# Where two layer norms stand in a pipelined cross-attention loop: the next inputs' statistics at the end of the batch in front, the finished rows' normalisation in the middle of the third step

### Which function is being tuned?

```python
x = _layernorm(x + self_attention(x, ...))                    # x1
# cross-attention, for each of 16 batches; x1 are the "latents"
xn, ln_lat = layer_norm(ctx, g1, b1), layer_norm(x1, g2, b2)
q  = ln_lat @ Wq
kv = concatenate([xn, ln_lat], axis=1) @ Wkv                  # 512 keys
weight = softmax(masked(q * scale @ (k * scale).T))           # 16 heads, 256 x 512
out = (weight @ v) @ Wout
x = _layernorm(x1 + out)                                      # x2
# experts
logits = x2 @ Wr + br                                         # 8 experts, the best 2 of each token
```

### What does the change do?

In VectorE's program `input_stats` leaves step 0 of the batch in which its result is used and comes last in step 7 of the batch in front (behind `v_part(V0, 3, 0)`); the first batch's is made ahead of the loop. `x2_of` leaves step 1 and comes in step 2 behind `part(0)`. TensorE's transpose of x2 and ScalarE's copy of it move in step 2 from ahead of the quad's transposes to behind them, between the second and the third projection. X2T becomes fill 8, and the projections in front of it fills 6 and 7.

```diff
-    CT, LT, X2T, LOGITS, PREFIX, NONE = 4, 5, 6, 10, 13, 25
-    KQ = (7, 8, 9, 11, 12, 14, 15, 16, 17, 19, 21, 22)
+    CT, LT, X2T, LOGITS, PREFIX, NONE = 4, 5, 8, 10, 13, 25
+    KQ = (6, 7, 9, 11, 12, 14, 15, 16, 17, 19, 21, 22)
...
 # scalar
-            before_ = {0: [v_part(V1, 0, 1)], 2: [take_x2_t]}
-            after_ = {0: [v_part(V1, 2, 1)], 1: [take_context, take_latents], 2: [part(0), part(1), part(2)],
+            before_ = {0: [v_part(V1, 0, 1)]}
+            after_ = {0: [v_part(V1, 2, 1)], 1: [take_context, take_latents], 2: [part(0), take_x2_t, part(1), part(2)],
...
-            one_pass(B - 1, before_, {0: [v_part(V1, 2, 1)], 3: [gate_margin]}, False)
+            one_pass(B - 1, before_, {0: [v_part(V1, 2, 1)], 2: [take_x2_t], 3: [gate_margin]}, False)
...
 # vector
-            steps = {0: [input_stats, v_part(V1, 1, 1), input_normalised], 1: [v_part(V1, 3, 1), residual_sum, x2_of],
-                     2: [part(0), part(1), part(2)], 3: [best_two, part(3), part(4)], 4: [list_places, part(5), part(6)],
-                     5: [part(7), part(8)], 6: [part(9), v_part(V0, 1, 0), part(10), spread_mask], 7: [part(11), v_part(V0, 3, 0)]}
-            last = {0: [v_part(V1, 1, 1)], 1: [v_part(V1, 3, 1), residual_sum, x2_of], 3: [best_two], 4: [list_places]}
+            def next_input_stats(b):
+                input_stats(b + 1)
+
+            steps = {0: [v_part(V1, 1, 1), input_normalised], 1: [v_part(V1, 3, 1), residual_sum],
+                     2: [part(0), x2_of, part(1), part(2)], 3: [best_two, part(3), part(4)], 4: [list_places, part(5), part(6)],
+                     5: [part(7), part(8)], 6: [part(9), v_part(V0, 1, 0), part(10), spread_mask], 7: [part(11), v_part(V0, 3, 0), next_input_stats]}
+            last = {0: [v_part(V1, 1, 1)], 1: [v_part(V1, 3, 1), residual_sum], 2: [x2_of], 3: [best_two], 4: [list_places]}
...
             dve.wait_ge(weights_split, N_WEIGHTS + 1)
+            input_stats(0)
             probabilities_of(0, 0)
...
 # tensor
-            before_ = {0: [second[0]], 1: [second[3]], 2: [x2_transposed, kq[0]], 3: [logits, kq[3]], 4: [prefixes, kq[5]],
+            before_ = {0: [second[0]], 1: [second[3]], 2: [kq[0]], 3: [logits, kq[3]], 4: [prefixes, kq[5]],
                        5: [kq[7]], 6: [kq[9]], 7: [kq[11]]}
-            after_ = {0: [second[1], second[2]], 1: [context_transposed, latents_transposed], 2: [kq[1], kq[2]], 3: [kq[4]],
+            after_ = {0: [second[1], second[2]], 1: [context_transposed, latents_transposed], 2: [kq[1], x2_transposed, kq[2]], 3: [kq[4]],
                       4: [kq[6]], 5: [kq[8], first[0]], 6: [first[1], kq[10]], 7: [first[2], first[3]]}
...
-            one_pass(B - 1, {0: [second[0]], 1: [second[3]], 2: [x2_transposed], 3: [logits], 4: [prefixes]},
-                     {0: [second[1], second[2]], 1: [skips((CT, LT))], 2: [skips(KQ[0:3])], 3: [skips(KQ[3:5])],
+            one_pass(B - 1, {0: [second[0]], 1: [second[3]], 3: [logits], 4: [prefixes]},
+                     {0: [second[1], second[2]], 1: [skips((CT, LT))], 2: [skips(KQ[0:2]), x2_transposed, skips(KQ[2:3])], 3: [skips(KQ[3:5])],
                       4: [skips(range(PREFIX + 1, FILLS))]}, False)
```

### What does the profiler show before the change?

The page is one execution under the profiler, slowest core; times in us unless marked ns, Lnnn a source line. Parts: engine busy times, 40 slices in busy tenths (PEclk is TensorE's granted clock), DMA queues, the critical chain, the costliest instruction groups (busy, mean ns, idle before and its releaser), DMA issues. The chain is left out here.

```text
span 2528.2 us, 62593 instructions
## 1 busy us (share of the span) xinstructions
PE 2289.9 (91%) x18072; PEld 1962.0 (78%) x18072; DVE 1860.8 (74%) x5340; ACT 1712.1 (68%) x4375; POOL 1063.2 (42%) x1098
## 2 busy tenths in 40 slices
PE   6899999995999999999999999999996399999990
PEld 5787787774777877788778877887785399999990
DVE  6888888884776677667766776667764387878866
ACT  5788888883766676667666766676664376766752
POOL 4454555536333443344344434343332234444424
PEclk9999999997999999999999999999998699999995
DMA  7565555551000000000000000000000477777766
GB/s 200 136 137 132 128 132 133 130 125 39 18 18 9 9 17 18 17 2 17 18 18 1 17 17 18 9 9 17 18 9 5 150 236 232 235 243 226 240 207 208
DMA packets 161045, 224.40 MB, mean 89 GB/s; under 512 B 33920, under 2 KB 127744, under 8 KB 160640
## 3 DMA queue, kind: packets, MB, share of 16 engines
q1 hardware_dynamic: 151008, 202.42, 28.8%
q0 software_dynamic: 9664, 20.53, 2.4%
q10 hardware_dynamic: 224, 0.00, 0.0%
HBM read 140.15 MB, written 24.01 MB: 65 GB/s over the span
## 5 line engine op out<-in xcount | busy, mean ns | idle before, releaser
L1350 POOL TENSOR_TENSOR x_ox_lo<-x_ox,x_ox_hi 128x256 fp32r<-128x256 f32 x129 | 127.3, 987 | 518.4 <-ACT x_ox_hi L1461 518.4
L1453 ACT COPY x_pt<-x_work 128x512 f32<-128x512 f32 x512 | 263.0, 603 | 93.8 <-PE x_work L1925 93.7
L501 ACT ACTIVATE prob<-prob,low 128x128 f32<-128x128 f32 (+1 forms) x512 | 229.2, 451 | 55.5 <-DVE low L728 55.4
L1941 PE MATMUL x_av<-x_pt,x_vx 128*64 128x256 f32 x2064 | 252.8, 387 | 1.9 <-ACT x_pt L1453 1.9
L1447 ACT ACTIVATE wox<-wox,x_low 128x512 f32<-128x512 f32 x256 | 182.2, 713 | 72.1 <-DVE x_low L1651 72.1
L1343 POOL TENSOR_TENSOR x_k_lo<-x_whole,x_k_hi 128x512 fp32r<-128x512 f32 x128 | 164.3, 1284 | 140.7 <-ACT x_k_hi L1494 135.0
L1631 DVE COPY x_whole<-x_proj 128x512 f32<-128x512 f32 x192 | 132.5, 690 | 119.2 <-PE x_proj L1840 118.0
L1941 PEld LDWEIGHTS x_av<-x_pt,x_vx 128*64 128x64 f32 x2064 | 138.2, 137 | 104.0 <-issue 49.3
L2310 ACT ACTIVATE h_t<-h_bank,b_s 128x256 f32<-128x256 f32 x312 | 131.0, 471 | 105.7 <-PE h_bank L2502 96.7
L2502 PE MATMUL h_bank<-xg_hi,w_hi 128*128 128x256 f32 x624 | 177.8, 285 | 23.7 <-DVE xg_lo L2375 22.3
L2261 POOL DMA_INDIRECT expert_rows<-y_s,tokens x78 | 99.0, 1269 | 233.5 <-DVE y_s L2410 215.5
(11 more groups left out here) (310 smaller groups left out, 8151.4 us busy)
## 6 DMA issues: line engine op xcount, KB each, us to landing
w_s<-w SPq DMA_DIRECT2D x156, 512.0 KB, 4.8
k_parts<-k_hi SPq DMA_DIRECT2D x128, 128.0 KB, 2.4
q_parts<-q_hi SPq DMA_DIRECT2D x128, 128.0 KB, 2.4
k_parts<-pos_parts SPq DMA_DIRECT2D x128, 64.0 KB, 2.4
k_parts<-k_lo SPq DMA_DIRECT2D x64, 128.0 KB, 2.4
q_parts<-q_lo SPq DMA_DIRECT2D x64, 128.0 KB, 2.4
w_s<-expert_rows SPq DMA_DIRECT2D x16, 512.0 KB, 4.9
b_s<-b SPq DMA_DIRECT2D x39, 128.0 KB, 2.9
```

Source lines behind the costliest of these rows:

```text
L501: ins = nc.scalar.activation(s, s, ACT.Exp, bias=low[:, u, c:c + 1], scale=-1.0, accum_out=den[:, u, c:c + 1])
L1350: pool.tensor_tensor(ox_lo[:, m % 2, :], ox[:, m % 2, :], ox_hi[:, m % 2, :].bitcast(F32), ALU.subtract).then_inc(ox_ready.sem, 1)
L1453: nc.scalar.copy(pt[:, PT_AT + u % QUAD, :], work[u % QUAD][:, :]).then_inc(pt_taken.sem, 1)
L1941: ins = matmul(av[DH_X * o:DH_X * (o + 1), 0:S], vx[:, n, DH_X * h:DH_X * (h + 1)], pt[:, u:u + 3:2, n * P:(n + 1) * P], start=(n == 0), s ...
```

### How long did it take before?

| | |
|---|---|
| kernel before, median of 3 runs | 2529.88 us |
| the profiled execution's own time | 2529.97 us |
| its span in the trace | 2528.2 us |
| TensorE busy | 2289.9 us, 91% |
| VectorE busy | 1860.8 us, 74% |
| ScalarE busy | 1712.1 us, 68% |
| GpSimd busy | 1063.2 us, 42% |

### What was predicted before the run?

The prediction took TensorE to set the pace in the cross-attention loop. It summed -20 + 4 + 31 = +15 us, less about 2 us saved in the last pass, to 2543 us, range 2531 to 2551.

### Did it help?

The edit cost 2.4% of the run time.

The changed kernel takes 2591.63 us, the median of 4 runs (2589.63 to 2592.68), beside 2529.37 us (2528.71 to 2531.02) for the kernel before on the same chip: ratio 1.0244, 95% interval 1.0226 to 1.0262, 62.3 us slower. The forecast was 2543 us.

What follows compares the result with a forecast made beforehand.

Steps and rivals of the forecast that it cites:

- the waits for x2 and its transpose go, -20 us, and a new wait of 0.3 us a pass comes: Cross-attention step 2: both TensorE waits vanish, about -20 us over 14 passes; the third projection's bank wait adds +4 us.
- the statistics stand in series with the loop's gap and reach TensorE undiminished: VectorE's loop end: the gap begins only after the last instruction, so TensorE waits 1.9 to 2.6 us more a pass.
- that the gap keeps its length, so that the sum for the statistics is 2.2 us a pass, +31 us: VectorE's loop end: with its 2.64 us idle gap, moved statistics cost TensorE 2.2 us a pass, +31 us over 14.
- The forecast's other side: VectorE's loop end: the 2.64 us gap runs beside the statistics, costing TensorE nothing; about 2514 us; chance of faster 0.13.

### Why was the prediction wrong?

**The main cause.** The change puts 11 instructions ahead of VectorE's loop (the first batch's statistics), and they push the loop's code to a worse place. Its first instructions then reach across a border of the 8.2 KB pieces in which code is fetched, and two fetches (two packets of the instruction queue in the trace) stand before the first masked score instead of one. VectorE's gap at the loop's end, idle time in which it waits for nothing that the profile shows, grew from 2.64 to 5.35 us. The moved statistics lie in series with this gap, and only the two together leave TensorE idle for 3.8 us in each pass, behind which its clock falls. That the code's place does it is shown: eight more instructions that do no work, ahead of the loop of the changed kernel, took it from 2591.6 to 2508.0 us, with one code packet instead of some 60 in 1000 us and a gap of 0.61 us. Eleven such instructions in the kernel before, with nothing else changed, cost it 18.7 us and gave a gap of 5.08 us. Where the border lies is inferred.

**Step: the waits for x2 and its transpose go, -20 us, and a new wait of 0.3 us a pass comes.** Right in size and sign for this kernel. The first two sank from 19.8 to at most 0.7 us, and a wait for the bank of the third projection came in each of 14 passes, 4.9 us or 0.35 us a pass (with what lies outside the loop it rose from 2.1 to 8.2 us). This half of the change alone, with the statistics left in step 0, took 2515.2 us against 2531.7.

**Step: the statistics stand in series with the loop's gap and reach TensorE undiminished.** Right as a mechanism: the gap begins behind the last of them. The first masked score starts 8.14 us after the value copy with the statistics behind the copy, and 5.52 us with them ahead of it, in idle time; that kernel took 2534.1 us, 57.5 us less. But "undiminished" holds only while the gap is there. With eight idle instructions ahead of the loop they are in series too, and TensorE does not wait for the scores in any pass from 700 to 1700 us.

**Step: that the gap keeps its length, so that the sum for the statistics is 2.2 us a pass, +31 us.** This is the step that failed. I took 2.64 us as a constant of the loop. It is the time of code fetches, and depends on where the loop's instructions lie: 2.64 us in the kernel before, 5.35 in the changed one, and 0.61 and 3.13 in the changed one with its loop moved on by 8 and by 33 instructions. The masked scores came 8.14 us after the value copy's start instead of 3.33, and TensorE's wait for them rose from 5.1 to 53.2 us in 14 passes, by 3.44 us a pass instead of 2.2: 48 us and not 31.

**A term that the sum lacked: TensorE's clock.** With an idle time of 3.8 us in each pass it fell to the lower level for a while, and 16 transposes took 3.67 us, where they took 2.31 us at full clock behind an idle time of 1.2 us. TensorE's busy time in 14 passes rose from 1130.2 to 1155.2 us for the same work, 1.8 us a pass. With the statistics in front of the last value copy it was 1130.3 us, and the clock held.

Two rows, over 14 passes of the kernel before and 14 of the changed one, show it (window and its length, then TensorE's busy time; the clock stands ahead of the last two numbers):

```profile
654.77:1808.51 1153.74, 1130.20 (x8647) 918.21 (x8645) 816.62 (x2409) 795.95 (x1907) 465.81 (x476) 1.00 0.05 14
...
660.99:1874.24 1213.25, 1155.23 (x8640) 943.52 (x8639) 792.40 (x2409) 793.60 (x1905) 466.16 (x476) 0.97 0.04 13
```

The parts make up the loop's loss: 3.44 for the scores, 1.8 for the clock and 0.35 for the bank, less 1.3 for x2 and its transpose, are 4.3 us a pass. The pass grew from 82.4 to 86.7 us, and 14 of them by 59.5 us; the other 3 us of the 62 lie outside these passes.

**Which way it could have gone.** The forecast's other side was that the gap runs beside the statistics, with 2514 us. It does not: the statistics put the first masked score off by 2.6 us (8.14 against 5.52). But a gain was near for another reason: with eight idle instructions ahead of the loop the changed kernel takes 2508.0 us. Even then the change loses against doing nothing: the kernel before with 19 of them, which put its loop in the same place, takes 2495.6 us. Without the gap there are no waits for x2 to remove and the wait for the bank is left. That wait is 4.9 of the 9.2 us by which 14 passes are longer; the other 4.3 us are busy time of TensorE and stay open.

### What carries over to other kernels?

Before anything is moved in a long hardware loop (here 363 instructions on VectorE), look at the idle time marked "issue" at the loop's end and at the packets of the instruction queue inside the loop. If both are there, try a few idle instructions ahead of the loop first: here 19 of them won 34.8 us, where the better half of the change won 16.5. A change of code order can look good or bad by where it pushes the loop: this one took 2591.6, 2544.9 or 2508.0 us with its loop begun at three places. Work put at this loop's end stood in series with the jump back, and cost least ahead of the last wait of the pass. And waits that a loop's gap causes can show up two steps later under another name.

### What did the runs show of the hardware?

- At the jump back to its loop's start VectorE stood idle for about 0.6 us or less when no code was fetched, 2.6 to 3.3 us with one fetch and 4.7 to 5.6 us with two. In the one-fetch case of the kernel before, another 0.8 us followed at the third masked score.
- A loop of 363 or 366 instructions ran without a fetch when it began at instruction 585 of the engine's program, and with some 60 packets in 1000 us when it began at 566, 577 or 610. Packets of 8.2 KB, the second gap of 0.8 us at the third score (begin at 566) and its absence at 577 put a border at about 580. With the 64 bytes an instruction of the Trainium skill ("Vector Engine (DVE) Microarchitecture Reference", section 1.2) the next ones follow at 128 each, an estimate. The loop that ran without a fetch then lies in three pieces and the others reach into a fourth. The border's exact place is inferred and was not measured by itself.
- TensorE's clock fell in all 14 passes where it waited 3.8 us for the scores, in 5 of 14 at 1.7 us and in 1 of 28 at 1.3 us, although the engine was busy for nearly all the rest of the pass.
